# Six moments of one stage in two groups and two banks, and table loads of GpSimd behind the landing of B and C

## What was changed

The row copy exists twice, `mrow0` and `mrow1`. The moments of orders 0 to 3 are summed as one group in the bank of `pQ`, those of orders 4 and 5 as a second group in a bank of `pX`. Each group signals `s_mrow` at its end and is copied by ScalarE in a step of its own. TensorE issues the moment of order 5 after the first two spreads. The columns wait for both rows and accumulate two matmuls for each of four blocks. On VectorE the statistics of the first two tiles stand behind the last power, those of the second one behind the merged row. GpSimd issues the load of `sel8` first and waits for `lBC` to have landed before the load of `cID` and those that follow.

```diff
-    mrow = at("mrow", 512, F32, a_W2Q + 10240)
+    mrow = [at("mrow0", 512, F32, a_W2Q + 10240), at("mrow1", 512, F32, a_W2Q + 27648)]
...
+                gp.dma_start(sel8[0:2 * NU, :], cS_in.ap()).then_inc(d_sel, 16)
+                gp.wait_ge(d_abc, 16)
                 gp.dma_start(cID[:, :], cID_in.ap()).then_inc(d_cid, 16)
-                gp.dma_start(sel8[0:2 * NU, :], cS_in.ap()).then_inc(d_sel, 16)
                 gp.dma_start(cQ[:, :], cQ_in.ap()).then_inc(d_tab, 16)
                 gp.dma_start(PF[:, :], cP_in.ap()).then_inc(d_tab, 16)
...
+                def moment_row(i):
+                    ac.wait_ge(s_mrow, i + 1)
+                    if i == 0:
+                        ac.wait_ge(s_mrg, 1)
+                    src = pQ[0:NMR, 512:1024] if i == 0 else pX[0:NMR, 0:512]
+                    ac.activation(mrow[i][0:NMR, :], src, AF.Copy, bias=0.0,
+                                  scale=1.0).then_inc(s_mev, 1)
...
                 gm_evict(0)
-                ac.wait_ge(s_mrg, 1)
-                ac.activation(mrow[0:NMR, :], pQ[0:NMR, 512:1024], AF.Copy, bias=0.0,
-                              scale=1.0).then_inc(s_mev, 1)
+                moment_row(0)
                 gm_evict(1)
                 sqrt1(0)
                 gm_evict(2)
+                moment_row(1)
                 normalise(0)
...
                 power(3)
-                stats(0)
                 dv.drain()
                 power(4)
-                stats(1)
                 dv.drain()
                 power(5)
-                aggregate(0)
+                stats(0)
                 dv.wait_ge(s_mrow, 1)
                 dv.wait_ge(d_gh, 16)
                 dv.tensor_tensor(mrg[0:2 * NU, :], pQ[0:2 * NU, 512:1024], gh[0:2 * NU, :],
                                  ALU.mult).then_inc(s_mrg, 1)
+                stats(1)
+                dv.drain()
+                aggregate(0)
                 finish_pair(0)
...
                 def moment(k):
                     te.wait_ge(s_w, k + 1)
-                    inst = te.matmul(pQ[0:NMR, 512:1024], cC[:, k * NMR:(k + 1) * NMR],
-                                     wk[k][:, :], start=(k == 0), stop=(k == NKX - 1))
-                    if k == NKX - 1:
+                    dst = pQ[0:NMR, 512:1024] if k < NU else pX[0:NMR, 0:512]
+                    inst = te.matmul(dst, cC[:, k * NMR:(k + 1) * NMR], wk[k][:, :],
+                                     start=(k in (0, NU)), stop=(k in (NU - 1, NKX - 1)))
+                    if k in (NU - 1, NKX - 1):
                         inst.then_inc(s_mrow, 1)
 
                 def moment_columns():
-                    te.wait_ge(s_mev, 1)
+                    te.wait_ge(s_mev, 2)
                     mom = pQ[:, 0:8 * NKX].rearrange("p (k h j) -> p j k h", h=2, j=4)
                     for j in range(4):
-                        inst = te.matmul(mom[:, j, :, :], mrow[0:NMR, j * 128:(j + 1) * 128],
-                                         cC[0:NMR, NKX * NMR:CW], start=True, stop=True)
+                        for i in range(2):
+                            inst = te.matmul(mom[:, j, :, :],
+                                             mrow[i][0:NMR, j * 128:(j + 1) * 128],
+                                             cC[0:NMR, NKX * NMR:CW], start=(i == 0),
+                                             stop=(i == 1))
                     inst.then_inc(s_mom, 1)
 
                 te.wait_ge(d_cC, 16)
-                for k in range(NKX):
+                for k in range(NKX - 1):
                     moment(k)
...
                 bc_pair(pW, 1)
+                moment(NKX - 1)
                 moment_columns()
```

## The computation

```python
xn = layernorm(x)                                   # x: (8, 2048, 1024)
# branch 1: a second layer norm, then a diagonal state space model with 64 states
u  = layernorm(xn) * ln_gamma + ln_beta
dt = exp(log_dt)
dA = exp(-exp(log_A) * dt[:, None])                 # (1024, 64)
dB = B_param * dt[:, None]
h  = dA * h + dB * u[..., None]                     # step by step over the 2048 rows
y  = einsum('dn,bdn->bd', C_param, h) + D_param * u
a  = xn + einsum('btd,ed->bte', y, W_out) + b_out
# branch 2: feed-forward with ternary weights
f  = gelu(xn @ ternary(W1).T + b1) @ ternary(W2).T + b2
out = x + a + f
```

## Baseline

| what | value |
|---|---|
| median of 3 runs | 567.54 us (567.41 to 568.27) |
| the profiled execution, its own time | 567.82 us |
| its span on the slowest core | 566.3 us (564.9 to 566.3 over the cores) |
| TensorE (PE) busy | 546.0 us, 96% of the span |
| VectorE (DVE) busy | 365.2 us, 64% |
| ScalarE (ACT) busy | 260.4 us, 46% |
| chain of waits, whole span | PE 89%, DVE 4%, issue 2%, ACT 1%, DMA 1% |

### One profiled run, no edit

The page is one execution under the profiler, slowest core; times in us unless marked ns, Lnnn a source line. Parts: engine busy times, 40 slices in busy tenths (PEclk is TensorE's granted clock), DMA queues, the critical chain, the costliest instruction groups (busy, mean ns, idle before and its releaser), DMA issues.

```text
span 566.3 us, 8882 instructions; the slowest of 8 cores (564.9 to 566.3 us)
## 1 busy us (share of the span) xinstructions
PE 546.0 (96%) x3292; PEld 276.5 (49%) x3292; DVE 365.2 (64%) x513; ACT 260.4 (46%) x333; POOL 32.9 (6%) x50
## 2 busy tenths in 40 slices
PE   4788999999999999999999999999999999999997
PEld 0376777776444444444444444444444444444443
DVE  5788888873799700000499899996766393754834
ACT  3668899988543577777534433320212012020200
POOL 6000000000000000000000000001111011010100
PEclk9789999999999999999999999999999999999999
DMA  8979999859879456558039920024876444655411
GB/s 219 183 230 315 322 304 297 298 177 339 256 223 328 156 194 224 212 183 273 1 115 308 304 91 0 1 75 80 242 197 148 150 75 148 149 125 171 76 76 75
DMA packets 21339, 103.96 MB, mean 184 GB/s; under 512 B 2822, under 2 KB 2822, under 8 KB 14384
## 3 DMA queue, kind: packets, MB, share of 16 engines
q1 hardware_dynamic: 15412, 83.65, 45.3%
q0 software_dynamic: 5584, 19.66, 15.0%
q10 hardware_dynamic: 300, 0.09, 0.1%
HBM read 88.98 MB, written 16.78 MB: 187 GB/s over the span
## 4 chain that ended last, share of the span: by engine, by line
PE 89%; DVE 4%; issue 2%; ACT 1%; DVEq 1%; DMA 1%; SPq 0%; ACTq 0%
PE pQ L1201 10%; PE pY L1201 10%; PE pQ L1208 10%; PE pW L1201 10%; PE pX L1201 10%; PE pW L1208 10%; PE pW L1100 7%; PE pX L1208 7%; PE pY L1208 7%; PE pY L1076 4%; PE pQ L1118 1%; DMA lBC_s<-abc 1%; DVE u L822 1%; PE pY L1083 1%; PE pX L1045 1%
## 5 line engine op out<-in xcount | busy, mean ns | idle before, releaser
L1201 PE MATMUL pQ<-xT,w1q 128*128 128x512 bf16 x256 | 57.9, 379 | 0.6 <-DVE w1q L903 0.6
L1201 PE MATMUL pW<-xT,w1q 128*128 128x512 bf16 x256 | 57.9, 379 | 0.0
L1201 PE MATMUL pX<-xT,w1q 128*128 128x512 bf16 x256 | 57.9, 379 | 0.0
L1201 PE MATMUL pY<-xT,w1q 128*128 128x512 bf16 x256 | 57.9, 379 | 0.0
L1208 PE MATMUL pW<-w2q,h 128*128 128x512 fp8e4 x256 | 56.6, 379 | 0.0
L1100 PE MATMUL pW<-woT,yT 128*128 128x512 bf16 x240 | 54.2, 379 | 0.3 <-ACT yws L619 0.3
L822 DVE TENSOR_TENSOR u<-xn,gm 128x1024 bf16<-128x1024 bf16 x80 | 49.5, 684 | 0.2 <-ACT xn L570 0.2
L922 DVE TENSOR_REDUCE tot<-ab 128x1 f32<-128x16 f32 x1 | 0.2, 169 | 76.5 <-ACT junk L690 76.5
L1208 PE MATMUL pQ<-w2q,h 128*128 128x512 fp8e4 x224 | 49.5, 379 | 0.0
L974 DVE TENSOR_TENSOR fold<-fold,fold 128x512 f32<-128x512 f32 x8 | 5.5, 691 | 58.5 <-ACT fold L703 58.5
L1076 PE MATMUL pY<-PP,u 128*128 128x128 bf16 x640 | 40.3, 224 | 0.9 <-ACT yT L612 0.9
(11 more groups left out here) (165 smaller groups left out, 819.3 us busy)
## 6 DMA issues: line engine op xcount, KB each, us to landing
kr<-w SPq DMA_DIRECT2D x20, 1024.0 KB, 6.5
p<-w SPq DMA_DIRECT2D x13, 1024.0 KB, 7.0
g<-w SPq DMA_DIRECT2D x9, 1024.0 KB, 9.9
gx<-x SPq DMA_DIRECT2D x16, 512.0 KB, 7.3
scr_yw<-yws POOLq DMA_DIRECT2D x16, 512.0 KB, 8.7
xr<-x SPq DMA_DIRECT2D x16, 512.0 KB, 4.7
xr<-scr_yw POOLq DMA_DIRECT2D x16, 512.0 KB, 7.3
out<-xr SPq DMA_DIRECT2D x15, 512.0 KB, 3.3
```

What stands on the lines that cost most here:

```text
L1201: inst = te.matmul(pA[n % 8], w1q8[:, f * 1024 + k * 128:f * 1024 + (k + 1) * 128], x3[:, k, :, :], start=(k == 0), stop=(k == 7))
```

## Forecast, written ahead of the run

The prediction took the chain of waits in the first 56 us, through B and C, moments, merged row and VectorE, as the bound; +0.9 to +1.7 less about 0.5 gave +0.7 us: 568.2 us, range 566.7 to 569.4.

## Measured

New time over old: 1.0029, so close to no change.

The changed kernel took 569.59 us (median of 7 runs, 568.66 to 569.94); the kernel before, timed beside it, took 567.77 us (7 runs, 567.41 to 568.55). The ratio is 1.0029, 95% interval 1.0017 to 1.0040: slower by 0.3%, or 1.65 us (0.0029 of 567.77).

The account below looks back on a forecast made before the run.

Parts of the forecast that it names:

- the larger term: Moment columns on TensorE: waiting for a second row and doubled to 16 matmuls, they delay the first `u` by 0.9 to 1.7 us.
- The merged row: On VectorE: needing only the first four moments, it begins near 16.35 us instead of 18.21, 1.85 us earlier.
- The first `u`: On VectorE: began at 23.24 us before; moves 0.9 us later, or some 1.7 us if TensorE's clock falls.
- The columns: On TensorE: begin after the second row, placed near 20.65 us, take about 1.9 us, and end near 22.65 us.
- half clock: TensorE at 1.2 GHz between 22 and 24 us, as before: last columns cost twice as much, shift some 1.7 us.
- the subtraction of "about 0.5": Landing of B and C, 6.84 us before: delayed table loads free shared queues, giving back an estimated 0.2 to 1.0 us.
- one block: Behind VectorE's first products, almost without a break: a shift of them reaches the end of the program.
- the tables would still land in time: Pool's delayed table loads: all those tables are needed much later than they would land.

## Looking back

### Why the prediction was right and wrong

The main cause of the 1.65 us, shown, is worth 1.28 us at the first `u`, VectorE's first product with a normalised tile: the moment columns, on which VectorE's next work and the last two spreads hang, now wait for a second copied row and are twice as many passes behind it, on six of eight cores mostly at half clock. On the slowest core VectorE sat idle 4.42 us for them. With the first half of the columns issued before the second row came, and all else as in the change, the ratio to the kernel before went from 1.0029 to 1.0000.

- The mechanism of the larger term was right, and so was its direction. The merged row was forecast 1.85 us earlier; over the eight cores it was 2.20 us earlier, counted from the first work on B and C (9.51 to 7.31 us). The gain was forecast to end in the moment columns, and did. The first `u` was forecast 0.9 to 1.7 us later; counted so, it came 1.28 us later (14.55 to 15.83 us).
- Within that term two sizes were off and partly cancelled, which is luck. The columns were placed at 20.75 us with 1.9 us of work at full clock, and half clock was named as a possibility for the last of them only; on the slowest core they started at 19.79 us, mainly because the merged row was earlier, and took 3.55 us, because nearly all passes ran at half clock.
- The step that failed is the subtraction of "about 0.5" for an earlier landing of B and C, which were said to share the queues with the table loads of GpSimd (Pool). First work on them began at 7.89 us on average before and at 7.92 us after. The trace of the kernel before shows why nothing was to be had: GpSimd's loads are on a queue of their own (q0, software), and on none of the eight cores had a packet of it moved when B and C landed. These are all the queues that moved anything on core 3 from 0 to 8.71 us, the landing (packets, MB, share of the 16 DMA engines):

```profile
q1 hardware_dynamic: 456, 1.42, 61.6%
q10 hardware_dynamic: 300, 0.09, 4.5%
```

- The runs agree. With the table loads' part of the change alone the ratio was 0.9998, though its interval (0.9987 to 1.0009) is too wide to exclude 0.5 us by itself; the change measured 1.0029 with that part and 1.0030 without it.
- A second term was missing: from the first `u` to the first feed-forward layer the changed kernel took 125.58 us (149.33 less 23.75), the kernel before 125.15 us (147.59 less 22.44), 0.43 us more. Most of it is one step of the tile loop, told in the last section. The prediction took everything behind the first `u` to move as one block. The two measured parts, 1.28 and 0.43 us, add up to 1.71 us, beside 1.65 us in the times. That the forecast's 0.9 to 1.7 us without the subtraction would hold 1.65 us is luck too, since it knew nothing of the 0.43.
- The forecast that the tables would still land in time held: with the late loads alone the interval to the first `u` was 14.62 us, against 14.55 before.
- The forecast time, 568.2 us with 566.7 to 569.4, was too low by 1.39 us: 0.5 us that did not come, 0.43 us that was not foreseen, and 0.23 us because the kernel before itself took 567.77 us beside the change and not the 567.54 of its first runs; the rest is within the spread. The median was 569.59 us. A time slower by over 0.2%, which it was, had been given a chance of 0.35, and one within 0.2% 0.50.

It takes the wait and the doubling together. With all sixteen passes made from the first row, so without the wait, the first `u` came 2.10 us earlier than with the change; with half of the passes issued ahead of the wait, and so eight behind it as before, it came 1.61 us earlier; the loss was 1.28. Either alone is enough to undo it. VectorE still waited for the columns then, 1.54 and 2.11 us on core 3, in place of 4.42.

### What to carry to other kernels

When a result is split so that its first part can leave early, follow the second part to its user as well: here the urgent rows came 2.20 us sooner, but the columns, which need all rows, were ready later, since they stood behind a copy that had two evictions ahead of it in an in-order list, and the first product came 1.28 us later. Issue the work of the part that is there before the wait for the other; that alone made the split neutral. Count no gain from lighter load traffic until a trace shows whose packets held up the transfer in question; here the queue that was lightened had moved nothing when the transfer landed.

### What the runs showed of the hardware

TensorE's clock gave and took about the same time. In the profiled execution of the change the merged row of core 3 began 6.85 us after the first work on B and C and that of core 4 8.19 us after it; on core 3 the moments' passes became faster earlier (0.86 us apart at 12 us and 0.43 us at 13.3 us by their weight loads; on core 4 they were 0.86 us apart until 14.9 us). The windows' clock column reads 1.00 through both stretches, so this rise is read from the spacing alone. Core 4's columns, in the timeline:

```profile
20.63 2.01 PE L1138 MATMUL pQ<-cCs,mrow 12*128 12x12 f32 x16 [1.43 <-ACT mrow L561]
22.88 0.23 DVE L857 TENSOR_TENSOR Va<-pQ,pars 128x48 bf16<-128x48 f32 x1 [2.88 <-PE pQ L1138]
```

They started later but ran mostly at full clock (granted 1.00 from 21 to 22 us, 0.66 in the microsecond after), 2.01 us against 3.55. VectorE's next step began 14.68 us after the first work on B and C there (22.88 less 8.20) and 14.87 us on core 3 (23.59 less 8.72). The core that gained from an early rise paid it back in an early fall. Over all eight cores the merged row began 6.85 to 8.19 us after the first work on B and C, the columns took 3.55 to 2.01 us, and VectorE's next step began at 14.58 to 14.87 us. The Trainium skill says on its page "TensorE: Matmul & The Clock Gate", Part 1, that the throttled state is the default and activity releases it. The faster passes during the moments agree, from 0.86 to 0.43 us apart; the clock column does not show it. With six more matmuls put ahead of the columns TensorE was 0.96 to 1.00 busy when the clock fell; that fall is not covered by that sentence alone, and what decides it stays open here.

The other finding is a step of the tile loop. The chain of waits of the changed kernel, core 3, from the third to the fourth output projection:

```profile
57.41 3.46 PE pW L1109 x16
60.87 0.08 issue
60.95 0.35 PE pQ L1063 x8
61.30 2.28 PE pY L1085 x40
...
64.69 3.45 PE pW L1109 x16
```

And with the table loads alone:

```profile
54.26 3.46 PE pW L1101 x16
57.72 0.19 PE pQ L1055 x8
57.91 2.25 PE pY L1077 x40
...
61.27 0.86 PE pW L1101 x4
```

The step took 7.28 us against 7.01. On cores 0, 3, 5 and 7, where it was read, it took 7.25 to 7.37 us in all five kernels with the two groups and 7.00 to 7.02 us in the kernel before and with the table loads alone. Steps of about 7.4 us occur further on in all these kernels; what is new is that this one is long. VectorE's products of that step start later, 0.55 us after its instruction before them began in place of 0.26 us with the table loads alone, with idle time that the timeline of the changed kernel ascribes to no other engine:

```profile
56.99 3.10 DVE L831 TENSOR_TENSOR u<-xn,gm 128x1024 bf16<-128x1024 bf16 x5 [0.21 <-issue]
```

Why VectorE paused there was not tried and stays open. The same step was long with the columns issued in two halves, whose first `u` came 0.33 us earlier than before (14.22 against 14.55 us) and which still ended level with the kernel before: from there to the feed-forward layer that kernel took 0.37 us longer (125.52 against 125.15 us).
